# AdaLN and a quantised linear layer on one core: every y kept or computed again in place of spilled, on 64-row halves of the array

**Trace summary.** The page is one execution under the profiler, slowest core; times in us unless marked ns, Lnnn a source line. Parts: engine busy times, 40 slices in busy tenths (PEclk is TensorE's granted clock), DMA queues, the critical chain, the costliest instruction groups (busy, mean ns, idle before and its releaser), DMA issues.

```text
span 393.6 us, 5707 instructions
## 1 busy us (share of the span) xinstructions
PE 353.4 (90%) x2122; PEld 224.4 (57%) x2122; DVE 269.6 (69%) x286; ACT 146.4 (37%) x136; POOL 41.3 (10%) x147
## 2 busy tenths in 40 slices
PE   1299878879799897599999999999999999999996
PEld 0099778868799897444444444444444444444442
DVE  0037775747566564667787777788777788888885
ACT  1135444434577544222333333233333233333320
POOL 1022211115542221000000000000000000000000
PEclk9999999999999999889999999999999999999999
DMA  7649999899999996019999999999999999999994
GB/s 262 218 160 338 329 353 411 307 356 361 329 334 343 380 363 234 2 47 304 364 346 401 343 363 358 366 361 360 382 353 385 357 345 386 335 391 359 368 329 181
DMA packets 36806, 126.61 MB, mean 322 GB/s; under 512 B 5938, under 2 KB 5939, under 8 KB 36788
## 3 DMA queue, kind: packets, MB, share of 16 engines
q1 hardware_dynamic: 34706, 125.85, 88.3%
q10 hardware_dynamic: 2082, 0.52, 0.6%
HBM read 81.27 MB, written 45.09 MB: 321 GB/s over the span
## 4 chain that ended last, share of the span: by engine, by line
PE 73%; DMA 21%; issue 2%; DVE 1%; SPq 1%; ACT 1%; DVEq 0%
PE ps_o L327 57%; PE ps_y L307 15%; DMA y_dram<-slots 11%; DMA slots<-in_x 9%; DMA slots<-in_ffn_b 1%; PE ps_o L282 1%; SPq L159 1%; PE ps_o L298 0%; ACT slots L366 0%; DVE y_max L423 0%; ACT x_q L381 0%; PE ps_o L292 0%; DVE slots L465 0%; DVE x_q L452 0%; DVE scal_row L405 0%
## 5 line engine op out<-in xcount | busy, mean ns | idle before, releaser
L327 PE MATMUL ps_o<-w_qt,x_q 128*128 128x512 f16 x1024 | 222.9, 381 | 2.0 <-DVE x_q L452 2.0
L327 PEld LDWEIGHTS ps_o<-w_qt,x_q 128*128 128x128 f16 x1024 | 100.6, 98 | 124.0 <-issue 4.5
L307 PE MATMUL ps_y<-w_sel,slots 128*128 128x128 f32 x1024 | 123.0, 280 | 24.1 <-DMA slots<-in_x 16.2
L307 PEld LDWEIGHTS ps_y<-w_sel,slots 128*128 128x128 f32 x1024 | 118.5, 195 | 28.9 <-DMA slots<-in_x 19.5
L381 ACT ACTIVATE x_q<-slots,scal 128x1024 int16<-128x1024 f32 x62 | 71.2, 1148 | 145.8 <-PE ps_o L327 145.8
L423 DVE TENSOR_REDUCE y_max<-slots 128x1 f32<-128x1024 f32 x62 | 75.2, 1219 | 64.4 <-ACT slots L366 64.2
L465 DVE SCALAR_TENSOR_TENSOR slots<-ps_o,scal,slots 128x1024 f32<-128x1024 f32 (+1 forms) x65 | 82.4, 1268 | 46.8 <-PE ps_o L327 46.8
L366 ACT ACTIVATE slots<-ps_y 128x1024 f32<-128x1024 f32 x62 | 63.5, 1024 | 75.5 <-PE ps_y L307 75.5
L459 DVE TENSOR_TENSOR slots<-slots,bias 128x1024 f32<-128x1024 f32 x64 | 78.0, 1219 | 0.0
L241 POOL COPY w_sel<-w_all 64x64 f32 x128 | 30.4, 237 | 112.3 <-PE ps_y L307 92.2
L452 DVE TENSOR_SCALAR x_q<-x_q 128x1024 f16<-128x1024 int16 x64 | 27.0, 421 | 1.3 <-ACT x_q L381 1.3
(11 more groups left out here) (24 smaller groups left out, 10.2 us busy)
## 6 DMA issues: line engine op xcount, KB each, us to landing
slots<-in_x SPq DMA_DIRECT2D x124, 512.0 KB, 5.8
out<-slots SPq DMA_DIRECT2D x63, 512.0 KB, 6.6
y_dram<-slots SPq DMA_DIRECT2D x22, 512.0 KB, 7.4
slots<-y_dram SPq DMA_DIRECT2D x22, 512.0 KB, 7.3
slots<-in_ffn_w SPq DMA_DIRECT2D x8, 512.0 KB, 6.6
w_all<-in_cond_w ACTq DMA_DIRECT2D x2, 256.0 KB, 14.9
out<-slots SPq DMA_DIRECT2D x2, 256.0 KB, 2.1
slots<-in_cond ACTq DMA_DIRECT2D x1, 0.5 KB
```

The source lines that it names most:

```text
L307: last = pe.matmul(ps_y[:, p % 2, c * P:(c + 1) * P], slots[:, p % RING, c * P:(c + 1) * P], w_sel[:, p % SELS, :], start=True, stop=True)
L327: return pe.matmul(ps_o[:, buf, half_out], x_q[:, buf, c * P:(c + 1) * P].bitcast(F16), w_qt[:, c, half_out], start=(c == 0), stop=(c == T ...
```

**Timings so far.**

- time, median of 3 runs: 396.05 us (395.44 to 397.85)
- profiled execution: its time, its span: 395.39 us, 393.6 us
- TensorE matmul busy: 353.4 us (90%)
- VectorE busy: 269.6 us (69%)
- ScalarE busy: 146.4 us (37%)
- GpSimd busy: 41.3 us (10%)
- DMA moved: 126.61 MB, mean 322 GB/s
- first y on TensorE, first product: 19.65 us, 167.29 us

**Task.**

```python
def _L0_cond_ref(x, weights, condition):
    W = weights[condition]
    return jnp.einsum('bct,bcd->bdt', x, W)

def _L0_ffn_ref(x, weight, bias):
    FP8_MAX = 448.0
    input_scale = jnp.maximum(jnp.max(jnp.abs(x)) / FP8_MAX, EPS)
    x_q = jnp.round(jnp.clip(x / input_scale, -FP8_MAX, FP8_MAX))
    weight_scale = jnp.maximum(jnp.max(jnp.abs(weight)) / FP8_MAX, EPS)
    weight_q = jnp.round(jnp.clip(weight / weight_scale, -FP8_MAX, FP8_MAX))
    out_q = jnp.einsum('bsi,oi->bso', x_q, weight_q)
    return (out_q * (input_scale * weight_scale)).astype(x.dtype) + bias
x = x + _L0_ffn_ref(_L0_cond_ref(x, L0_cond_weights, itok_B_0_15), L0_ffn_weight, L0_ffn_bias)
```

**Modification.**

- No y is spilled. 17 pairs (`late`: every third of the first 48, and pair 61) are only reduced in the first stage, straight from PSUM. Their y is computed a second time in the second stage, just ahead of the product before theirs, from the x that is loaded again for the sum in any case.
- y is computed with 64-row halves: for each chunk of 128 columns of x, two matmuls on the two row halves of the array, each with 64 x 128 weights (x) and 64 x 64 moving (the condition's matrix), in place of one with 128 x 128 weights and 128 x 128 moving. The halves' results go to different banks of PSUM, and ScalarE puts them in order as it copies or rounds.
- The host hands over the weight transposed and the condition matrices as 128 contiguous rows. TensorE's 64 transposes of the weight and ScalarE's 8 copies of them are left out. GpSimd quantises the weight in two operations for each of 8 chunks, where it had one and VectorE clipped.
- The bias is broadcast by a DMA, where TensorE and ScalarE did it at the start.
- In the second stage VectorE finishes a product before it clips the y after next and adds the bias to the next x. The x of a step is loaded 3 steps ahead (5 for the late ones) in place of 4.
- SBUF has 48 slots in place of 44.

```diff
-    IN_RING = range(LAST, LAST + 4)
-    spilled = [p for p in range(LAST) if (p % 4 == 2 if p < 24 else p % 2 == 0)]
-    kept = [p for p in range(PAIRS - 2) if p not in spilled and p not in IN_RING]
-    N_SPILL = len(spilled)
+    late = [p for p in range(48) if p % 3 == 2] + [PAIRS - 3]
+    kept = [p for p in range(LAST) if p not in late]
...
-    order = [62, 63, 60, 61, 56, 57, 58, 59] + [p for p in kept if p < LAST] + spilled
-    FIRST_BACK = PAIRS - N_SPILL
...
+    order = [62, 63, 61, 56, 57, 58, 59, 60] + kept + late[:-1]
+    FIRST_LATE = PAIRS - len(late) + 1
+    late_steps = [2] + list(range(FIRST_LATE, PAIRS))
...
         w_all = sb("w_all", [P, NCOND, D], F32)
-        w_sel = sb("w_sel", [P, SELS, P], F32)
+        w_sel = sb("w_sel", [P, SELS, D], F32)
...
         scal = sb("scal", [P, 4], F32)
-        y_dram = nc.dram_tensor("y_dram", [N_SPILL * P, T], F32)
...
         def w_int(c):
-            return slots[:, W_AT + c, 0:T // 2].bitcast(I16)
-        def w_q(c):
-            return slots[:, W_AT + c, 0:T // 2].bitcast(F16)
+            return w_qt[:, c, :].bitcast(I16)
...
         ps_y = ctx.enter_context(nc.psum_tensor("ps_y", [P, 2, T], F32))
+        y_tiles = ps_y[:, :, :].rearrange("p b (h c d) -> p b h c d", h=2, c=TC)
...
-            def spill(p):
-                sp.wait_ge(s_ycopy, 2 + p + 1)
-                j = spilled.index(p)
-                sp.dma_start(y_dram[j * P:(j + 1) * P, :], slots[:, p % RING, :]).then_inc(s_spill[p % RING], 16)
...
-            load_x(0)
-            load_x(1)
-            load_x(2)
-            sp.dma_start(bias_row, ffn_b.rearrange("(a o) -> a o", a=1)).then_inc(s_biasrow, 16)
-            for p in range(3, RING):
+            for p in range(RING):
                 load_x(p)
-            for p in range(LAST + LAG):
-                if p < LAST and p not in spilled:
-                    sp.wait_ge(s_y, RING + p + 1)
-                    load_x(p + RING)
-                if p - 1 in spilled:
...
-                if p - LAG in spilled:
-                    sp.wait_ge(s_yred, 2 + p - LAG + 1)
-                    sp.wait_ge(s_spill[(p - LAG) % RING], 16 * spills_in(p - LAG))
-                    load_x(p - LAG + RING)
-                if p % 3 == 0 and p // 3 < OC:
+            for p in range(LAST):
+                sp.wait_ge(s_y, RING + p + 1)
+                load_x(p + RING)
+                if p % 3 == 0 and p // 3 < TC:
                     c = p // 3
-                    sp.dma_start(w_raw(c), ffn_w[c * P:(c + 1) * P, :]).then_inc(s_wload[c], 16)
+                    sp.dma_start(w_raw(c), ffn_wt[c * P:(c + 1) * P, :]).then_inc(s_wload[c], 16)
+                if p == 3 * TC:
+                    sp.dma_start(bias[:, :], ffn_b.rearrange("(a o) -> a o", a=1).broadcast_to([P, O])
+                                 ).then_inc(s_bias, 16)
...
             def load_again(n):
-                sp.wait_ge(s_round, n - 1)
+                if n == 4 or n >= FIRST_LATE:
+                    m = slot_freed(n)
+                    sp.wait_ge(s_stored[m % RING], 16 * (m // RING + 1))
+                else:
+                    sp.wait_ge(s_round, max(n, 4))
                 sp.dma_start(slots[:, x_slot2(n), :], x_rows[order[n] * P:(order[n] + 1) * P, :]
                              ).then_inc(s_xback[n % RING], 16)
...
-            def y_back(j):
-                m = after_store(j)
-                sp.wait_ge(s_stored[m % RING], 16 * (m // RING + 1))
-                sp.dma_start(slots[:, x_slot2(m), :], y_dram[j * P:(j + 1) * P, :]).then_inc(s_yback[j % 4], 16)
-            for n in range(PAIRS - 1):
-                if 4 <= n + 4 < PAIRS:
-                    load_again(n + 4)
+            store(0)
+            load_again(3)
+            store(1)
+            load_again(4)
+            for n in range(2, PAIRS - 1):
+                if n + 3 < FIRST_LATE:
+                    load_again(n + 3)
+                elif n + 5 < PAIRS:
+                    if n + 3 == FIRST_LATE:
+                        load_again(n + 3)
+                        load_again(n + 4)
+                    load_again(n + 5)
                 store(n)
...
-                for j in range(N_SPILL):
-                    if after_store(j) == n - LAG:
-                        y_back(j)
...
+                for c in range(TC):
+                    if w_turn_at(c) == p:
+                        pool.wait_ge(s_sel, p + 1)
+                        pool.tensor_scalar(w_int(c), w_raw(c), scal[:, 0:1], -Q_MAX, ALU.mult, ALU.max
+                                           ).then_inc(s_wint, 1)
+                        pool.wait_ge(s_wint, c + 1)
+                    if w_turn_at(TC + c) == p:
+                        pool.wait_ge(s_sel, p + 1)
+                        pool.tensor_scalar(w_qt[:, c, :], w_int(c), Q_MAX, 0.0, ALU.min, ALU.add).then_inc(s_wqt, 1)
+                        pool.wait_ge(s_wqt, c + 1)
...
+            for k, n in enumerate(late_steps):
+                p = order[n]
+                idx = conditions(p // 2 * 2)
+                select_pair(p % 2, idx, k % SELS, RING - SELS + PAIRS + k + 1)
...
-            def turn_w(c):
-                pe.wait_ge(s_wclip, c + 1)
-                pe.wait_ge(s_wqt, c + 1)
-                for t in range(TC):
-                    last = pe.matmul(ps_o[:, c % 2, t * P:(t + 1) * P], w_q(c)[:, t * P:(t + 1) * P],
-                                     ident16, start=True, stop=True)
-                last.then_inc(s_wtr, 1)
...
+            def y_of(slot, k, buf):
+                pe.wait_ge(s_sel, k + 1)
+                for c in range(TC):
+                    for h in range(2):
+                        rows = slice(h * C, (h + 1) * C)
+                        last = pe.matmul(y_tiles[:, buf, h, c, :], slots[rows, slot, c * P:(c + 1) * P],
+                                         w_sel[rows, k % SELS, :], start=True, stop=True, tile_position=(h * C, 0))
+                last.then_inc(s_y, 1)
+            def first_y(p):
                 pe.wait_ge(s_xload[p % RING], (p // RING + 1) * 16)
-                pe.wait_ge(s_sel, p + 1)
-                pe.wait_ge(s_ycopy, p + 1)
-                for c in range(TC):
-                    last = pe.matmul(ps_y[:, p % 2, c * P:(c + 1) * P], slots[:, p % RING, c * P:(c + 1) * P],
-                                     w_sel[:, p % SELS, :], start=True, stop=True)
-                last.then_inc(s_y, 1)
+                if p >= 2:
+                    if p - 2 in late:
+                        pe.wait_ge(s_yred, p - 2 + 1)
+                    else:
+                        pe.wait_ge(s_ycopy, copies_to(p - 2))
+                y_of(p % RING, p, p % 2)
+            def late_y(n):
+                if n >= FIRST_LATE:
+                    pe.wait_ge(s_xback[n % RING], 16 * xback_count(n))
+                pe.wait_ge(s_round, n - 1)
+                y_of(x_slot2(n), PAIRS + late_steps.index(n), n % 2)
...
+            for r in range(RING):
+                if r + 1 == 2:
+                    late_y(2)
+                product(0, r)
+            with pe.Fori(1, FIRST_LATE // RING - 1) as turn:
                 for r in range(RING):
                     product(turn, r)
-            for r in range(RING - 1):
-                product(TURNS - 1, r)
+            for n in range(FIRST_LATE - RING, PAIRS - 1):
+                if n + 1 >= FIRST_LATE:
+                    late_y(n + 1)
+                product(n // RING, n % RING)
...
-            for h in range(2):
-                act.dma_start(w_all[h * C:(h + 1) * C, :, :], cond_w.rearrange("k c d -> c k d")
-                              ).then_inc(s_wcond, 16)
-            act.sem_inc(s_ycopy, 2)
-            act.sem_inc(s_wqt, 2)
-            act.wait_ge(s_bcast, 1)
-            act.activation(bias[:, :], ps_o[:, 0, :], ACT.Copy).then_inc(s_bias, 1)
-            def copy_y(p):
-                act.wait_ge(s_y, RING + p + 1)
-                act.activation(slots[:, y_slot(p), :], ps_y[:, p % 2, :], ACT.Copy).then_inc(s_ycopy, 1)
-            def copy_w(c):
-                act.wait_ge(s_wtr, c + 1)
-                act.activation(w_qt[:, :, c * P:(c + 1) * P], ps_o[:, c % 2, :].rearrange("p (c o) -> p c o", c=TC),
-                               ACT.Copy).then_inc(s_wqt, 1)
+            act.dma_start(w_all[:, :, :], cond_w.rearrange("p (k d) -> p k d", k=NCOND)).then_inc(s_wcond, 16)
...
+                act.wait_ge(s_main, n + 1)
+                if n < 2 or n in late_steps:
+                    if n in late_steps:
+                        act.wait_ge(s_y, RING + PAIRS + late_steps.index(n) + 1)
+                    out, y = in_order(x_q[:, n % 2, :]), ordered(y_tiles[:, n % 2])
                 else:
-                    if n >= FIRST_BACK:
-                        j = n - FIRST_BACK
-                        act.wait_ge(s_yback[j % 4], 16 * (j // 4 + 1))
-                    round_y(n, slots[:, y_slot2(n), :])
```

(209 more changed lines are left out.)

7 lines of the change are left out of this document (removed).

**Outcome.** Slower: a run takes 26.7% more time than it did.

The changed kernel takes 502.25 us (501.74 to 502.91, 4 runs) against 396.2 us: ratio 1.267, 95% interval 1.263 to 1.271. It is slower by 106 us (107.8 us between the spans of the profiled executions, 501.4 and 393.6 us).

What follows compares the result with a forecast made beforehand. DMA was to bound the first stage and TensorE the second: 120 + 223 + 17 x 1.5 = 368.5, plus 3 us shape changes, 3.3 tail and 2.4 outside the span, about 377 us; predicted 378, range 362 to 400.

Steps and rivals of the forecast that it cites:

- the time of a y on halves: TensorE: 1.5 us for each y, an estimate between about 1.0 (full gain) and 1.84 (none).
- a first stage that the DMAs set: First stage: remaining loads of 38.8 MB take 111 us on the DMAs, so products can start at about 120 us.
- The way to slower that I named: Both stages: halves' weight loads run serially at 116 ns, a y takes 3.7 us, about 545 us; slower given 0.22.
- The traffic: First stage: 22 spills, 11.5 MB or about 33 us, go; the spilled reads of the second stage go too.
- The first y: Start of the first stage: with contiguous rows of condition weights it starts near 8.5 us, in place of 19.65.
- The second stage: TensorE sets its pace: 223 us as before, plus 17 y at 1.5 us each.
- changes between array shapes: TensorE: switching between array shapes adds 3 us to the total.
- A slip in the sum: Total time: with 1.0 us for a y, the forecast gave 367 us.

**Why the prediction was wrong.**

I predicted 378 us, faster, and the kernel takes 502.25 us. y is what a pair of x gives with its conditions' weights; the first stage forms all 64 for the maximum, the second multiplies them with the quantised weights and now forms 17 of them again.

The main cause is the clock of TensorE. With y computed on two 64-row halves, the engine stays at its lower level, 1.2 GHz, for the whole first stage, though its matmuls are busy all the time from 10 to 80 us. The trace's first record of the full clock begins at 242.2 us, in place of 24.1. A y takes 3.42 us in place of 1.84, a weight load of it 330 ns in place of 192, and the first product starts at 237 us in place of 167. Putting the whole array back, and nothing else, brought 432.5 us; the halves put alone into the kernel before brought 481.0 us. It is the clock, and not that the halves get in each other's way. With nearly all of a y's columns streamed twice by each half, which is more work, the kernel took 438.6 us, with weight loads of 188 ns that had not been touched. Whole-array matmuls of 512 columns put between the y took 628 ns in the first stage, and the products of the same run, of the same shape, 379 ns in the second.

Point by point:

- The step that failed is the time of a y on halves. I took 1.5 us, between full gain (1.0) and none (1.84), and from it a first stage that the DMAs set, with products from 120 us on. Measured, a y takes 3.42 us in the first stage, at the lower clock, which I did not consider, and 1.93 us in the second, at the full clock. That is no gain even there: a y on the whole array takes 1.78 us in the same place. Products start at 237.3 us. No run came to a first stage set by the DMAs: with the whole array and fast GpSimd operations TensorE set it, and the first product came at 136.7 us.
- Why half the columns bring nothing at the full clock is in part argued. The columns do not set the pace of a y on halves: with nearly twice as many, a y took the same 1.93 us. What is left is the weight loads, twice as many and of 128 columns in either form. The sign was in the rows of the kernel before, where the weight loads of y, 118.5 us, kept PEld nearly as busy as the matmuls kept PE:

```profile
L307 PE MATMUL ps_y<-w_sel,slots 128*128 128x128 f32 x1024 | 123.0, 280 | 24.1 <-DMA slots<-in_x 16.2
```

  A y on halves is 32 loads, 60 ns each, or 120 ns for a pair, about what one load on the whole array takes (1.84 us for 16, 115 ns). The Trainium skill (TensorEngine Tiling (Array Packing), Key Properties) states that different tiles can execute weight loads and matmuls in parallel. The 1.93 us agree with that; loads of 60 ns one after the other, or a fixed price of each instruction, would give the same, and no run tells these apart.
- The way to slower that I named was loads of the halves one after another at 116 ns, 3.7 us for a y in both stages and 545 us. The size was near for the first stage, for another reason, and wrong for the second, where a y takes 1.93 us.
- The traffic was right in kind: the spills and their reads went, and 126.6 MB became 104.8. The first y starts at 9.1 us (I said 8.5).
- The second stage was right in kind: TensorE sets it, and 17 y are added to it, at 1.93 us plus 0.11 us more for the product behind each (3.56 us; 3.45 behind a y on the whole array). These are 34.7 us of the 37.8 us by which the time from the first product to the end grew; I had 25.5 us for the y. The 3 us that I added for changes between array shapes had no row behind them; 17 times 0.11 us are 1.9 us. TensorE's wait for the x of the first y formed again at the end, whose load took 7.03 us, is 2.3 us more.
- Missed altogether: GpSimd. Its operations on the weight went from 8 of 1.15 us to 16 of 3.7 us. Behind y of 3.42 us they are hidden, so they are no part of the 106 us; with the clock up they end the first stage. With multiply-and-add in the place of multiply-and-max and min-and-add, 1.12 and 1.04 us each, the whole-array kernel went from 432.5 to 400.65 us.
- What the change could have brought: with the halves and the slow GpSimd operations both undone it takes 400.65 us, 1.5% more than the kernel before. The first product comes 30.6 us earlier, by no spills, an earlier first y and no transposes together, and the second stage is 32.9 us longer by y computed again on the engine that sets it.
- A slip in the sum: with 1.0 us for a y it comes to 368.7 us, not 367. It changes nothing.

What stays open is why y on halves with 64 columns leaves the clock down, and why two matmuls of 512 columns between them do not raise it. The runs show only that it rises with the columns of the halves doubled, and with y on the whole array.

The Trainium skill (TensorE: Matmul & The Clock Gate, What's actually happening) says that the lower clock is the default and that activity releases it. The kernel before agrees: its first y, at 19.65 us, ran at the lower clock, and the record of the full clock begins at 24.1 us. In the changed kernel a busy share of 100% from 10 to 80 us did not bring it.

**What to carry to other kernels.**

Before packing a small matmul onto part of the array, see whether its weight loads or its columns set the pace: here PEld was nearly as busy as PE, and half the columns brought nothing. Then look at the durations of single instructions, not at the busy share or the printed clock alone: an engine that is 100% busy may be at half speed, and the same instruction in two stages, or one whole-array matmul as a yardstick, shows it. An operation that is put into another form needs a price of its own: on GpSimd multiply-and-max took 3.70 us and multiply-and-add 1.12 us for the same elements. Work moved from a DMA-bound stage to a TensorE-bound one has to be paid at TensorE's price there: here 32.9 us in the second stage stood against 30.6 us gained in the first.
